# Attention of eight sequences: when the scheduler hands TensorE the sums over the values

## The chip, the cores and the metric

The kernel runs on the 8 cores of one Trainium2 chip. Each core takes one of the 8 sequences of 1024 tokens and nothing passes between cores. The metric is the device time of the slowest core in microseconds. Before the change three runs gave 238.52, 239.14 and 241.14 us.

## The reference

Per sequence, with a width of 256 and 16 heads of 16, the output of the first sub-layer goes into the second:

```python
xn = layernorm(x) * ln_gamma + ln_beta
q, k, v = heads(xn @ Wq + bq), heads(xn @ Wk + bk), heads(xn @ Wv + bv)
q, k = apply_rope(q), apply_rope(k)
scores = einsum('bhid,bhjd->bhij', q, k) / sqrt(16)
scores = scores * mask + (1.0 - mask) * -1e9        # causal
out = softmax(scores) @ v                           # (L, 16 * 16)
x = layernorm(x + (x + out @ Wo + bo))
x_prev = x one token earlier (zeros for the first)
xr, xk = mu_r * x + (1 - mu_r) * x_prev, mu_k * x + (1 - mu_k) * x_prev
ffn = sigmoid(xr @ W_r.T) * (square(relu(xk @ W_k.T)) @ W_v.T)
x = layernorm(x + ffn)
```

## The kernel before, in words

**Stages.** A prologue normalises x, turns it, projects q and k, rotates them and cuts them into bf16 parts that are stacked over 96 rows, so that one bf16 product has the accuracy of fp32. Attention then runs in 12 stages: the tokens 0 to 511, 512 to 767 and 768 to 1023, each for 4 groups of 4 heads. Stage n has two passes.

**First pass** (`max` steps). TensorE writes scores with the queries in the rows (L1047, banks 0 to 2) and VectorE takes the maximum of each row (L731 on the diagonal, L734 elsewhere). When a stage's maxima are complete, VectorE splits them into three bf16 parts, TensorE turns them (`mturn`, L1057) and two DMAs carry them through HBM into three extra rows of the stack of queries (`mwrite`, `mload`), so that the second pass subtracts them within its product.

**Second pass.** A *unit* is one tile of 128 keys against all queries of the stage. A `weights` step makes the scores of one bank with the keys in the rows (L1075: two heads of 256 queries, or one of 512, or four of 128), in turn in banks 3 to 5, and ScalarE takes the exponential of that bank into one of four buffers `probs` (L914). Units on the diagonal are then cut by GpSimd (`cut`, L608). A `pv` step multiplies the values with these weights (L1097) and adds into bank 6. Its stationary operand is 128 by 32 in fp32 and each of the four heads has its own 32 columns of TensorE; the trace has two records for each such fp32 product, 8 for a step. A unit wider than 256 queries has two `pv` steps (a, b). After a stage's last unit ScalarE copies bank 6 out (`osum`, L923), TensorE turns it (`oturn`, L1110) and VectorE divides (`onorm`, L782, L784).

**Feed-forward.** Five blocks e = 0 to 4 of 2, 2, 2, 1 and 1 tiles of 128 tokens follow as their attention gets complete: `aturn` (L1122), `oproj` (L986), layer norm on VectorE and GpSimd, `yturn` (L1135), `kproj` (L1144), `rproj` and `kv` (both L986). "Dense product" below is one of `oproj`, `kproj`, `rproj`, `kv`: 8 matmul records of 256 columns for a block of two tiles. L986 and L1144 are helpers or lines shared by several of them, told apart by the weights' names.

**What sets the order.** Every engine works through its instructions strictly as they are written. `attention_order()` (L105) writes them: a clock `now` runs with costs set down in the code (microseconds of every step), and at each turn TensorE gets the first thing that its rules find ready: a turn of maxima, a first-pass bank, a `pv` piece, a `weights` bank, a dense step. `cut[U]` is the time at which the weights of unit U are there by this reckoning. The other engines' lists follow from the same loop, and so do the SyncE queue's transfers. The real engines then wait by semaphores only: a first-pass product for the read of its bank three banks earlier, a `weights` product likewise for ScalarE's read three banks earlier and for the `pv` of the unit four earlier (the buffer), a `pv` for its weights.

Of the kernel before, what the change touches and what calls it, by code (L numbers as in the profile page):

```python
# [77 lines left out]
def second_pass_units(t0, t1):  # L78

    before, diagonal = list(range(t0)), list(range(t0, t1))  # L80
    order = before[:1]
    for j in range(max(t0, t1 - t0)):
        order += diagonal[j:j + 1] + before[1 + j:2 + j]
    return [(j, max(0, j - t0) * P, j >= t0) for j in order]
# [3 lines left out]
UNITS = [(n, *u) for n, (t0, t1, g) in enumerate(STAGES) for u in second_pass_units(t0, t1)]  # L88
WIDTH = [(STAGES[n][1] - STAGES[n][0]) * P - o for n, j, o, _ in UNITS]
FIRST_UNIT = [min(U for U, u in enumerate(UNITS) if u[0] == n) for n in range(NS)]  # L90
LAST_UNIT = [max(U for U, u in enumerate(UNITS) if u[0] == n) for n in range(NS)]
# [3 lines left out]
PIECES = [(U, k) for U in range(len(UNITS)) for k in range(2 if WIDTH[U] > CH // 2 else 1)]  # L95
# [9 lines left out]
def attention_order():  # L105
# [3 lines left out]
    steps, now = [], 30.0  # L109
# [5 lines left out]
    item, entry, piece = 0, 0, 0  # L115
    s1_read, s2_read, cut = [], [], {}
# [11 lines left out]
    def feed_forward(e):  # L128
# [7 lines left out]
            (("ff", e), "DVE", 0.6), (("z", e), "DVE", 0.6), (("moments2", e), "DVE", 0.9),  # L136
            (("rdev2", e), "POOL", 1.2), (("ln2", e), "DVE", 0.7), (("out", e), "SP", 0.5))]

    def in_turn(step):

        return (step[0], step[1] - 1 if len(step) == 2 else None) not in ahead

    while item < len(items) or piece < len(PIECES) or chains or feed < NE:

        for chain in chains:
            while chain[1] and chain[1][0][1] != "PE" and chain[0] <= now and in_turn(chain[1][0][0]):
                step, engine, us = chain[1].pop(0)
                ahead.discard(step)
                free[engine] = max(free[engine], chain[0]) + us
                chain[0] = free[engine] + (2.3 if engine == "SP" else 0.15)  # L150
                steps.append(step)
                opened.difference_update({banks.get((kind, step[1])) for kind in READ_BY if READ_BY[kind] == step[0]})
                if step[0] == "mload":
                    shifted[step[1]] = chain[0]
                if step[0] == "cut":
                    cut[step[1]] = chain[0]
                if step[0] == "onorm":
                    normed[step[1]] = chain[0]
        chains = [c for c in chains if c[1]]

        if feed < NE and normed[READY[feed]] <= now and not any(c[1][-1][0] == ("out", BEFORE.get(feed)) for c in chains):
            chains.append([now, feed_forward(feed)])
            ahead |= {step for step, *_ in chains[-1][1]}
            feed += 1
        waiting = [c for c in chains if c[1] and c[1][0][1] == "PE" and c[0] <= now and in_turn(c[1][0][0])]
        turns = [c for c in waiting if c[1][0][0][0] == "mturn"]
        over = item == len(items) and not any(step[0] == "mturn" for c in chains for step, *_ in c[1])
# [12 lines left out]
        elif item < len(items) and s1_open and all(stacks[u][STAGES[n][2]] <= now for u in range(STAGES[n][0] // CT + 1)):  # L180
# [7 lines left out]
            if i == len(ITEMS[n]) - 1:  # L188
                chains.append([free["DVE"], [(("highest", n), "DVE", 0.1), (("split", n), "DVE", 0.5), (("mturn", n), "PE"),
                                             (("mrow", n), "DVE", 0.2), (("mwrite", n), "SP", 0.3), (("mload", n), "SP", 0.3)]])  # L190
        elif piece < len(PIECES) and cut.get(PIECES[piece][0], 1e9) <= now:
            U, k = PIECES[piece]
            steps.append(("pv", U, k))
            now += WIDTH[U] / (2 if WIDTH[U] > CH // 2 else 1) * HG / 2300
# [6 lines left out]
        elif (entry < len(ENTRIES) and (len(s2_read) < N2 or s2_read[-N2] <= now)  # L201
              and shifted[UNITS[ENTRIES[entry][0]][0]] <= now
              and (ENTRIES[entry][0] < RING or LAST_PIECE[ENTRIES[entry][0] - RING] < piece)):
            U, heads = ENTRIES[entry]
# [21 lines left out]


STEPS, DENSE_BANK = attention_order()


# [968 lines left out]
```

How the kernel before makes its waits and increments, by code:

```python
                def write_part(n, u, part):  # L440
                    made = (s_high, s_middle, s_low)[part][n]
                    if n == "q":
                        sp.wait_ge(made, 2 * u + 2)
                        sp.dma_start(q_dram[u, part].rearrange("c p t -> p c t"), parts["q"][:, u, part])\
                          .then_inc(s_written[u], 16)
                    else:
                        s0, number = KPART.index(part), KPART.count(part)
                        for c in range(2):
                            sp.wait_ge(made, 2 * u + c + 1)
                            sp.dma_start(k_dram[u, s0:s0 + number, c].rearrange("s p t -> p s t"),
                                         parts["k"][:, u, part, c].unsqueeze(1).to_broadcast([P, number, CH]))\
                              .then_inc(s_written[u], 16)
# [1 line left out]
                def load_stacks(u, g):  # L454
                    heads = slice(g * HG, (g + 1) * HG)
                    sp.wait_ge(s_written[u], WRITTEN)
                    sp.dma_start(k_st[0:STACK, heads, tokens(u)],
                                 k_dram[u].rearrange("s c (r h) t -> (s c r) h t", h=H)[:, heads, :])\
                      .then_inc(s_stack[u][g], 16)
                    for s0, number in QRUNS:
                        sp.dma_start(q_st[s0 * DH:(s0 + number) * DH, heads, tokens(u)],
                                     q_dram[u, 0:number].rearrange("s c (r h) t -> (s c r) h t", h=H)[:, heads, :])\
                          .then_inc(s_stack[u][g], 16)
```

## Time and profile before

| | |
|---|---|
| runs | 238.52, 239.14, 241.14 us (median 239.14) |
| profiled execution, slowest core (1) | span 238.1 us, first to last instruction |
| all cores in it | 230.1 to 238.1 us |
| medians of the two dies | 234.7 and 234.6 us, clock 0.918 and 0.919 |
| busy on core 1 | PE 204.2, DVE 173.7, ACT 111.3, POOL 70.1 us |

The profiled execution is known by its span; what lies around the span is not shown, and the fastest timed run is 0.4 us above it, the median 1.0 us. A matmul's record lasts from its start until its result is written, so records overlap: the pace of TensorE is the distance of the starts. Clock is the share of 2.4 GHz that was granted. PE is TensorE's matmul, PEld its weight load, DVE VectorE, ACT ScalarE, POOL GpSimd, SPq the SyncE queue.

### The profile page before, as it was taken

How to read it: one execution, taken by the hardware profiler on the slowest of the kernel's cores; microseconds unless marked ns; L12 is line 12 of the kernel's file. 1: busy time of each engine (PE TensorE's matmuls, PEld its weight loads, DVE VectorE, ACT ScalarE, POOL GpSimd, SP SyncE). 2: the span in 40 equal slices, each digit the busy share in tenths (PEclk: the TensorE clock that was granted, in tenths of full speed). 3: DMA queues.
4: the chain of work that ended last, by engine and by line, in shares of the span. 5: the costliest groups of instructions: out<-in, count | busy, mean ns of one | idle time of the engine just before them, and what ended most of it. 6: DMA issues, size and time to landing. Idle time of an engine off the chain costs nothing.

```text
span 238.1 us, 4422 instructions; the slowest of 8 cores (230.1 to 238.1 us)
## 1 busy us (share of the span) xinstructions
PE 204.2 (86%) x1454; PEld 113.4 (48%) x1454; DVE 173.7 (73%) x548; ACT 111.3 (47%) x218; POOL 70.1 (29%) x100
## 2 busy tenths in 40 slices
PE   7499881997798499799999999999999999979680
PEld 7454431662223155344454456445545666457660
DVE  0675998489968379998998888997887704544833
ACT  2030752153153266383675545666566587633120
POOL 2360629638024135623410202420120302302102
PEclk9857996599659689999999999999999999999677
DMA  5991568997299900000000000000000010100011
GB/s 151 291 199 37 188 211 169 194 216 260 90 176 180 180 8 5 3 5 2 1 5 3 3 0 6 0 3 2 0 5 0 5 45 0 48 0 3 0 44 44
DMA packets 17183, 16.58 MB, mean 70 GB/s; under 512 B 1816, under 2 KB 16649, under 8 KB 17161
## 3 DMA queue, kind: packets, MB, share of 16 engines
q1 hardware_dynamic: 17161, 16.30, 29.0%
q8 instruction: 12, 0.20, 0.4%
q14 instruction: 10, 0.08, 0.1%
HBM read 10.33 MB, written 5.87 MB: 68 GB/s over the span
## 4 chain that ended last, share of the span: by engine, by line
PE 54%; DVE 25%; DMA 9%; issue 5%; ACT 2%; SPq 2%; POOL 2%; POOLq 0%; DVEq 0%; ACTq 0%
PE bank L1097 12%; PE bank L1075 11%; PE bank L1047 10%; PE bank L986 10%; DVE junk L731 5%; DMA max_rows<-mturn 5%; DVE mx L734 4%; PE bank L1144 4%; PE bank L978 2%; DMA x_sb<-in_x 2%; DVE stats L639 2%; DVE mulc L663 1%; DVE rot_k L670 1%; DVE muls L663 1%; DMA q_stack<-max_rows 1%
## 5 line engine op out<-in xcount | busy, mean ns | idle before, releaser
L914 ACT ACTIVATE probs<-bank 128x512 f32<-128x512 f32 (+1 forms) x148 | 76.3, 592 | 43.6 <-PE bank L1075 43.0
L731 DVE CUSTOM_DVE_ANT_0 junk<-bank,causal 128x128 bf16<-128x128 f32 (+3 forms) x128 | 56.3, 485 | 14.6 <-PE bank L1047 14.2
L1047 PE MATMUL bank<-k_stack,q_stack 96*128 96x512 bf16 (+3 forms) x192 | 55.6, 353 | 2.8 <-DVE mx L731 1.6
L1075 PE MATMUL bank<-q_stack,k_stack 99*128 99x256 bf16 (+3 forms) x288 | 50.3, 284 | 4.3 <-DMA q_stack<-max_rows 3.2
L608 POOL TENSOR_SCALAR_AFFINE_SELECT probs<-probs 128x512 f32<-128x512 f32 x32 | 20.4, 645 | 90.4 <-ACT probs L914 90.4
L1097 PE MATMUL bank<-probs,v_padded 128*32 128x256 f32 (+2 forms) x640 | 45.7, 373 | 1.4 <-POOL probs L608 1.1
L734 DVE TENSOR_REDUCE mx<-bank 128x1 f32<-128x512 f32 x64 | 41.5, 683 | 5.6 <-PE bank L1047 5.6
L1075 PEld LDWEIGHTS bank<-q_stack,k_stack 99*128 99x128 bf16 x288 | 24.0, 99 | 26.4 <-issue 10.4
L1047 PEld LDWEIGHTS bank<-k_stack,q_stack 96*128 96x128 bf16 x192 | 17.9, 103 | 28.8 <-issue 14.7
L1097 PEld LDWEIGHTS bank<-probs,v_padded 128*32 128x32 f32 x640 | 14.3, 109 | 19.7 <-issue 16.7
L986 PE MATMUL bank<-w_v,xnT 128*128 128x256 f32 x32 | 10.7, 465 | 6.8 <-ACT v_padded L876 5.2
L531 POOL TENSOR_SCALAR vare<-mv 128x2 f32<-128x2 f32 (+2 forms) x12 | 2.3, 192 | 42.9 <-DVE mv L644 42.7
L923 ACT ACTIVATE osum<-bank 128x256 f32<-128x256 f32 (+1 forms) x12 | 5.5, 455 | 18.9 <-PE bank L1097 18.9
L834 DVE SCALAR_TENSOR_TENSOR z<-r_sb,bank 128x512 f32<-128x512 f32 (+1 forms) x5 | 2.9, 579 | 13.2 <-PE bank L986 13.2
L986 PEld LDWEIGHTS bank<-w_v,xnT 128*128 128x128 f32 x32 | 6.6, 229 | 10.6 <-issue 7.5
L1144 PE MATMUL bank<-xk,w_kk 128*128 128x256 f32 (+1 forms) x40 | 9.7, 406 | 2.1 <-DVE xk L823 2.1
L978 PE MATMUL bank<-xnT,w_k 128*128 128x512 f32 x16 | 9.6, 758 | 1.1 <-ACT xnT L858 1.1
L731 DVE DVE_READ_ACCUMULATOR2_ANT mx<- 128x1 f32 x128 | 10.5, 82 | 0.0
L1144 PEld LDWEIGHTS bank<-xk,w_kk 128*128 128x128 f32 x40 | 7.9, 245 | 3.0 <-DVE xk L823 2.5
L986 PE MATMUL bank<-w_r,xr 128*128 128x256 f32 x32 | 8.9, 428 | 0.0
L534 POOL TENSOR_TENSOR rdev<-vare,exponent 128x2 f32<-128x2 f32 (+2 forms) x12 | 8.5, 705 | 1.0
L864 ACT ACTIVATE parts_k<-rot_k 128x512 bf16<-128x512 f32 x4 | 2.5, 630 | 12.8 <-DVE rot_k L669 10.6
(93 smaller groups left out, 247.9 us busy)
## 6 DMA issues: line engine op xcount, KB each, us to landing
k_stack<-k_parts SPq DMA_DIRECT2D x8, 384.0 KB, 7.5
k_parts<-parts_k SPq DMA_DIRECT2D x4, 384.0 KB, 7.1
q_parts<-parts_q SPq DMA_DIRECT2D x6, 256.0 KB, 2.3
q_stack<-q_parts SPq DMA_DIRECT2D x8, 192.0 KB, 7.7
x_sb<-in_x SPq DMA_DIRECT2D x2, 512.0 KB, 6.6
k_parts<-parts_k SPq DMA_DIRECT2D x4, 256.0 KB, 4.8
q_stack<-q_parts SPq DMA_DIRECT2D x8, 128.0 KB, 8.1
out<-zo SPq DMA_DIRECT2D x3, 256.0 KB, 2.2
```

The lines of the kernel that those rows point to most:

```text
L534: pool.tensor_tensor(rdev[:, n, 0:tiles], vare[:, n, 0:tiles], exponent[:, 0:tiles], ALU.pow)\
L608: pool.affine_select(out=tile, in_=tile, compare_op=ALU.is_ge, fill=0.0, base=0, pattern=[[0, HG], [1, P]], channel_multiplier=-1).then_in ...
L731: ins = dve.tensor_tensor_reduce(junk[:, slot, k * w:(k + 1) * w], scores, causal[:, CH - w:], 1.0, LOWEST, ALU.add, ALU.max, dst)
L734: ins = dve.tensor_reduce(dst, scores, AX.X, ALU.max)
L914: act.activation(probs[:, U % RING, heads[0]:heads[-1] + 1, 0:w], banks[S2_BANKS[i % N2]][:, 0:w * len(heads)] .rearrange("p (h t) -> p h ...
L923: act.activation(osum[:, n % 2, 0:w], banks[ACC][:, 0:w], ACT.Identity).then_inc(s_osum, 1)
L978: ins = pe.matmul(bank[:, :], w_sb[n][:, k, c * P:(c + 1) * P], xnT[:, u, k, :], start=(k == 0), stop=(k == KC - 1))
L986: ins = pe.matmul(bank[:, t * D:(t + 1) * D], src[:, k, t * P:(t + 1) * P], w_sb[w][:, k, :], start=(k == 0), stop=(k == KC - 1))
L1047: ins = pe.matmul(banks[S1_BANKS[slot]][:, k * w:(k + 1) * w], q_st[0:STACK, g * HG + h, t * P:(t + 1) * P], k_st[0:STACK, g * HG + h, hal ...
L1075: ins = pe.matmul(banks[S2_BANKS[i % N2]][:, k * w:(k + 1) * w], k_st[0:STACK + SHIFT, g * HG + h, j * P:(j + 1) * P], q_st[0:STACK + SHIF ...
L1097: ins = pe.matmul(banks[ACC][VW * h:VW * (h + 1), o + part * w:o + (part + 1) * w], v_pad[:, j, g * HG + h, :], probs[:, U % RING, h, part ...
L1144: ins = pe.matmul(bank[:, m * width(e):(m + 1) * width(e)], w_sb["kk"][:, k, m * P:(m + 1) * P], turned(xk, e)[:, k, :], start=(k == 0), s ...
```

## The change

A `pv` piece that opens a pair of units, counted from the first unit of its stage, is no longer taken when its own weights are there: it waits until those of the unit behind it are there too, by the planner's clock. Pieces that go on with a pair, and the last unit of a stage, are taken as before.

```diff
+    def run_ready(piece):
+
+        U = PIECES[piece][0]
+        if cut.get(U, 1e9) > now:
+            return False
+        first = min(V for V in range(len(UNITS)) if UNITS[V][0] == UNITS[U][0])
+        begun = (U - first) % 2 == 1 or piece and PIECES[piece - 1][0] == U
+        return begun or U == LAST_UNIT[UNITS[U][0]] or cut.get(U + 1, 1e9) <= now
...
-        elif piece < len(PIECES) and cut.get(PIECES[piece][0], 1e9) <= now:
+        elif piece < len(PIECES) and run_ready(piece):
```

No instruction is added or removed. Lines behind the new function are 9 further down in the changed kernel (L1097 is L1106 there). The 80 `pv` steps stand in 66 groups of neighbours before, and in 53 now. The order below is that of the instructions, with bank and buffer numbers left out.

**TensorE, between the end of stage 0's second pass and the start of stage 1's** (`mparts` is the turn of maxima, `osum` that of stage 0's sums; L1075 with 128x512 is stage 1's first weights, which wait for its maxima's DMA). Before:

```order
L1047 MATMUL bank<-k_stack,q_stack 128x512
L1097 MATMUL bank<-probs,v_padded 32x128 x4
L1057 MATMUL bank<-ident,mparts 48x128
L1047 MATMUL bank<-k_stack,q_stack 128x512
L1075 MATMUL bank<-q_stack,k_stack 128x512 x2
L1047 MATMUL bank<-k_stack,q_stack 128x512 x2
L1075 MATMUL bank<-q_stack,k_stack 128x512 x2
L1047 MATMUL bank<-k_stack,q_stack 128x512
L1075 MATMUL bank<-q_stack,k_stack 128x384
L1110 MATMUL bank<-ident,osum 128x128 x4
```

and with the change:

```order
L1056 MATMUL bank<-k_stack,q_stack 128x384
L1106 MATMUL bank<-probs,v_padded 32x128 x4
L1056 MATMUL bank<-k_stack,q_stack 128x384
L1056 MATMUL bank<-k_stack,q_stack 128x512
L1066 MATMUL bank<-ident,mparts 48x128
L1119 MATMUL bank<-ident,osum 128x128 x4
L1056 MATMUL bank<-k_stack,q_stack 128x512 x3
L1084 MATMUL bank<-q_stack,k_stack 128x512 x2
L1056 MATMUL bank<-k_stack,q_stack 128x512
L1084 MATMUL bank<-q_stack,k_stack 128x512 x2
L1084 MATMUL bank<-q_stack,k_stack 128x384
```

Three first-pass banks and the turn of stage 0's sums stand between the turn of maxima and stage 1's first weights, where one first-pass bank stood.

**TensorE, stages 10 and 11, from the turn of block 2's attention to the first sums of stage 11.** Before:

```order
L1122 MATMUL bank<-ident,oattn 128x128 x4
L1075 MATMUL bank<-q_stack,k_stack 128x256 x4
L1097 MATMUL bank<-probs,v_padded 32x256 x4
L1075 MATMUL bank<-q_stack,k_stack 128x256 x2
L986 MATMUL bank<-w_r,xr 128x256 x4
L1097 MATMUL bank<-probs,v_padded 32x256 x8
L1075 MATMUL bank<-q_stack,k_stack 128x256 x6
L986 MATMUL bank<-w_vv,ka 128x256 x4
L1097 MATMUL bank<-probs,v_padded 32x256 x4
L1075 MATMUL bank<-q_stack,k_stack 128x256 x6
L1110 MATMUL bank<-ident,osum 128x128 x2
L1097 MATMUL bank<-probs,v_padded 32x256 x4
```

and with the change:

```order
L1131 MATMUL bank<-ident,oattn 128x128 x4
L1084 MATMUL bank<-q_stack,k_stack 128x256 x8
L995 MATMUL bank<-w_o,atT 128x256 x4
L1106 MATMUL bank<-probs,v_padded 32x256 x4
L1106 MATMUL bank<-probs,v_padded 32x128 x4
L1106 MATMUL bank<-probs,v_padded 32x256 x8
L1084 MATMUL bank<-q_stack,k_stack 128x256 x14
L1106 MATMUL bank<-probs,v_padded 32x256 x8
```

Here x8 of L1075 is four banks and x14 is seven banks. With the change seven banks of weights follow one another without another product between them; before, never more than three do in this piece, and `rproj` and `kv` of block 1 stand between them.

**VectorE, behind the last sums over the values** (y, z and zo of 128x512 or two times 128x256 belong to block 2, those of 128x256 alone to blocks 3 and 4). Before:

```order
L795 TENSOR_TENSOR y<-x_sb,bank 128x256
L639 BN_STATS stats<-y 128x6
L644 BN_AGGR mv<-stats 128x2
L653 TENSOR_SCALAR y<-y,mv,rdev 128x256
L795 TENSOR_TENSOR y<-x_sb,bank 128x256
L639 BN_STATS stats<-y 128x6
L644 BN_AGGR mv<-stats 128x2
L653 TENSOR_SCALAR y<-y,mv,rdev 128x256
L834 SCALAR_TENSOR_TENSOR z<-r_sb,bank 128x512
L813 TENSOR_TENSOR dx<-y1T 128x2x128
L841 SCALAR_TENSOR_TENSOR z<-z,y 128x512
```

and with the change:

```order
L793 TENSOR_TENSOR oattn<-bank,orec 128x2x64
L843 SCALAR_TENSOR_TENSOR z<-r_sb,bank 128x512
L850 SCALAR_TENSOR_TENSOR z<-z,y 128x512
L648 BN_STATS stats<-z 128x6 x2
L653 BN_AGGR mv<-stats 128x2 x2
L662 TENSOR_SCALAR zo<-z,mv,rdev 128x256 x2
L804 TENSOR_TENSOR y<-x_sb,bank 128x256 x2
L648 BN_STATS stats<-y 128x6
L653 BN_AGGR mv<-stats 128x2
L648 BN_STATS stats<-y 128x6
```

Block 2's last three operations and its layer norm stand ahead of the first residual sum of blocks 3 and 4; before they stood behind. On the SyncE queue the write of block 0's output moves ahead of the transfers of the maxima of stages 10 and 11.

## Rows read from the trace of the kernel before

**Rows 1.** The page: TensorE's busy time, and the chain that ended last.

```profile
PE 204.2 (86%) x1454; PEld 113.4 (48%) x1454; DVE 173.7 (73%) x548; ACT 111.3 (47%) x218; POOL 70.1 (29%) x100
...
PE 54%; DVE 25%; DMA 9%; issue 5%; ACT 2%; SPq 2%; POOL 2%; POOLq 0%; DVEq 0%; ACTq 0%
```

**Rows 2.** Busy us by stretch: PE, PEld, DVE, ACT, POOL, clock, DMA, GB/s.

```profile
80.00:181.40 101.40, 97.56 (x866) 49.08 (x866) 89.31 (x280) 60.90 (x120) 26.41 (x38) 0.97 0.05 10
181.40:210.00 28.60, 28.03 (x265) 16.80 (x263) 12.25 (x40) 20.07 (x39) 5.19 (x10) 1.00 0.06 20
210.00:238.10 28.10, 17.69 (x74) 14.55 (x74) 14.52 (x43) 5.89 (x14) 3.85 (x10) 0.83 0.06 19
```

**Rows 3.** Timeline of PE: start, us, line, names, shapes, count.

```profile
101.73 0.38 PE L1047 MATMUL bank<-k_stack,q_stack 96*128 96x512 bf16 x1
101.95 0.88 PE L1075 MATMUL bank<-q_stack,k_stack 99*128 99x512 bf16 x2
...
106.44 0.39 PE L1047 MATMUL bank<-k_stack,q_stack 96*128 96x512 bf16 x1 [0.38 <-DVE mx L734]
106.75 0.64 PE L1097 MATMUL bank<-probs,v_padded 128*32 128x256 f32 x8
...
198.30 0.64 PE L1097 MATMUL bank<-probs,v_padded 128*32 128x256 f32 x8
198.88 0.83 PE L1075 MATMUL bank<-q_stack,k_stack 99*128 99x256 bf16 x6
```

**Rows 4.** L1097 by source: idle of its engine before it, us, times.

```profile
  issue: 16.7, 59
```

**Rows 5.** Timeline of PE around the first wait of stage 1's second pass.

```profile
77.07 0.39 PE L1047 MATMUL bank<-k_stack,q_stack 96*128 96x512 bf16 x1
80.67 1.04 PE L1075 MATMUL bank<-q_stack,k_stack 99*128 99x512 bf16 x2 [3.21 <-DMA q_stack<-max_rows]
...
83.95 1.06 PE L1110 MATMUL bank<-ident,osum 128*128 128x128 f32 x4
```

**Rows 6.** Busy time by stretch behind that wait.

```profile
80.00:85.00 5.00, 4.33 (x13) 2.25 (x14) 2.00 (x5) 2.66 (x5) 0.63 (x1) 0.50 0.69 143
```

**Rows 7.** Timeline of PE in the last stages.

```profile
182.12 0.83 PE L1075 MATMUL bank<-q_stack,k_stack 99*128 99x256 bf16 x6
...
201.06 1.89 PE L986 MATMUL bank<-w_o,atT 128*128 128x256 f32 x8
202.89 1.07 PE L1097 MATMUL bank<-probs,v_padded 128*32 128x256 f32 x16
203.89 0.83 PE L1075 MATMUL bank<-q_stack,k_stack 99*128 99x128 bf16 x8
...
204.98 0.88 PE L1075 MATMUL bank<-q_stack,k_stack 99*128 99x256 bf16 x4 [0.25 <-ACT probs L914]
...
208.91 1.07 PE L1097 MATMUL bank<-probs,v_padded 128*32 128x256 f32 x16
```

**Rows 8.** Timeline of ACT there, weights of two heads each.

```profile
185.35 0.38 ACT L923 ACTIVATE osum<-bank 128x256 f32<-128x256 f32 x1 [1.23 <-PE bank L1097]
185.63 2.63 ACT L914 ACTIVATE probs<-bank 128x512 f32<-128x512 f32 x5
...
204.32 4.85 ACT L914 ACTIVATE probs<-bank 128x512 f32<-128x512 f32 x9 [2.19 <-PE bank L1075]
```

**Rows 9.** Timeline of DVE after the last sum over the values.

```profile
215.21 0.42 DVE L795 TENSOR_TENSOR y<-x_sb,bank 128x256 f32<-128x256 f32 x1 [2.68 <-PE bank L986]
...
222.68 0.75 DVE L639 BATCH_NORM_STATS2 stats<-z 128x6 f32<-128x256 f32 x2
...
224.92 0.74 DVE L653 TENSOR_SCALAR zo<-z,mv,rdev 128x256 f32<-128x256 f32 x2 [0.71 <-POOL rdev L534]
...
235.44 0.41 DVE L653 TENSOR_SCALAR zo<-z,mv,rdev 128x256 f32<-128x256 f32 x1 [1.04 <-POOL rdev L534]
```

**Rows 10.** Timeline of PE there.

```profile
222.48 3.85 PE L1144 MATMUL bank<-xk,w_kk 128*128 128x128 f32 x16 [1.62 <-DVE xk L823]
```

## The prediction

> **What bounds the kernel now.** The first view is the page's busy time and chain [rows 1]: TensorE is busy 204.2 of 238.1 us and has 54% of the chain, VectorE 25%, DMA 9%. A mean over a span hides stages, so the second view is busy time by stretch [rows 2]. From 80 us to the last maximum at 181.4 us TensorE is busy 97.6 of 101.4 us at clock 0.97 and VectorE 89.3: both are nearly full, TensorE a little more. From there to the last sum over the values at 210 us TensorE is busy 28.0 of 28.6, VectorE only 12.3, ScalarE 20.1. The last 28.1 us are a chain of short operations with idle time on all engines. Ahead of 80 us the start is bound by transfers and by the first row maxima; it ends in a wait of TensorE for the first maxima of stage 1, 3.21 us, until 80.67 us [rows 5].
>
> **The switch to the narrow products and back.** The starts in the timeline tell TensorE's pace. A product of 512 bf16 columns takes 0.22 us to the next one (101.73 to 101.95), but 0.31 when a `pv` follows (106.44 to 106.75) [rows 3]. A `pv` of 256 columns alone takes 0.58 us to what follows (198.30 to 198.88) [rows 3], two together 1.00 (202.89 to 203.89) [rows 7]. So a piece costs 0.42 to 0.43, and a group 0.15 at its end and 0.09 at its start: about 0.25 us a group. The idle time of the weight load that goes with it, 16.7 us over 59 groups, is 0.28 a time [rows 4]. This is the only thing that the change can save; the work itself stays.
>
> **The sum, part by part**, on core 1, the slowest.
>
> *Groups.* 66 become 53, 13 fewer. By the written order one lies ahead of the wait at 80 us, where TensorE waits anyway: 0. Seven lie between there and the first weights of stage 10, five behind. 12 x 0.25 = 3.0 us less. Bounds: 0 (if what waits next takes it all) and 3.4 (12 x 0.28).
>
> *The wait at 80 us.* Its end is set by a DMA, which the change does not move: SyncE's queue is the same up to there. With the change two more first-pass banks and the turn of stage 0's sums stand ahead of it, and VectorE makes their two maxima while it waits. At clock 0.50, which holds from 80 to 85 us [rows 6], they cost 2 x 0.44 (twice the 0.22 of rows 3) and 0.86 (the 1.06 of the turn less 0.2 by which records overlap) [rows 5] = 1.7 us; at full clock 0.9. I take 1.3 us less. TensorE's idle stretch gets shorter by as much, and the clock may then not fall: the 4.3 busy us from 80 to 85 would take half. At most 1.5 us less, since VectorE has its own work from 85 us on; I take 0.3.
>
> *The last two stages.* Here is what the change costs. Before, from the first weights of stage 10 (182.12 us plus one bank, 182.34) [rows 7] to the last sum (208.91 plus 1.07) it is 27.6 us, and five dense products are spread among the weights. With the change `kv` of block 0 and `kproj` and `rproj` of block 1 come earlier, one `pv` and a turn too, and `kproj` of block 2 comes in from the end. A dense product is 1.73 us (201.06 to 202.89, less the 0.09 of the following `pv`) [rows 7]. What leaves is 3 x 1.73 + 0.43 + 0.15 = 5.8 us; it is work done earlier and costs the same there. `kproj` of block 2 adds 1.73.
> Four banks of weights without anything else between them meet the ring of three: the first of a row starts at 203.89, ScalarE takes it from 204.32, and the fourth starts at 204.98, 1.09 us behind the first [rows 7, 8], where three take 0.66. ScalarE reads one bank per 0.5 us (five in 2.63, one taking 0.6) [rows 8]. With these figures I went along the changed order. The turn of block 2's attention and four banks behind three others: `oproj` waits for ScalarE's copy, about 1.1 us. The seven banks ahead of the two sums: the seventh can start only when the fourth is read, 1.2 us. The ends of stages 10 and 11, where a `pv` follows its own last weights at once: 0.4 and 1.1. One at the head of stage 10: 0.2. Together 4.0 us of waits. Before, going along the same stretch, 0.75 are left. So 3.25 us more, and with the 1.73 of `kproj` the stretch gives back 5.0 of what the groups bring.
> The Trainium skill ("TensorEngine Tiling (Array Packing)", PSUM Bottleneck) says that packing products onto parts of the array quickens TensorE but not the emptying of PSUM, which can become the limit. Taken as a limit on rate alone it would not bind here and the 3.25 us would fall away (3.2 us less than my sum); taken as a limit of the ring it is what the rows show.
>
> *After the last sum.* Before, the first residual sum of blocks 3 and 4 is at 215.21, 5.2 us behind the last sum over the values [rows 9]. With the change `rproj` and `kv` of block 2 stand ahead of the turns of blocks 3 and 4 (3.5 us instead of the 1.8 of `kproj`), and its three last operations and layer norm ahead of the residual sums on VectorE: moments to normalised output is 222.68 to 225.66, 3.0 us, most of it a wait for GpSimd [rows 9]. Followed through: `kv` ends at +3.9, z at +5.3, its norm at +8.3, the two residual sums at +9.1, and both norms at +12.1; then `kproj` of block 3 starts at +13.2, where it starts at +12.5 now (222.48) [rows 10]. From there both orders are the same, 13.4 us to the last write-out [rows 9, 10]. 0.7 us more; bounds -1.7 (only the `kproj` that leaves this stretch counts) and 2.5 (the norm's 3.0 us come in nearly full).
>
> *The middle, 80 to 182 us.* The rows before show no such order, so the cost is bounded: below by 0 (first-pass banks stand between the weights nearly everywhere), above by 3 us, as much as the last stages lose; VectorE, 89.3 of 101.4, gets about 4 us of block 0's and block 1's operations on top and loses 1.3. I take 0.6, near the lower end, since a wait for ScalarE there costs what is shown in rows 7 only where four banks meet.
>
> *SyncE's queue.* Block 0's output goes ahead of the transfers of the maxima of stages 10 and 11. Its norm is ahead of them on VectorE too, so it does not hold them; those maxima are wanted ten steps later: 0.
>
> Sum: -3.0 - 1.3 - 0.3 + 3.25 + 1.73 + 0.7 + 0.6 = +1.7 us. On the span of 238.1 this is 239.8; the runs stand 0.4 to 3.0 above that span, the median 1.0. I go by the median: 239.14 + 1.7 = 240.8 us.
>
> **The rivals.**
> *A, the groups' gain survives (faster).* If stages 10 and 11 hide their waits, as they would if ScalarE ran ahead, the 3.25 falls away, and if the clock stays up behind the wait at 80 us another 1.2 comes: 240.8 - 3.25 - 1.2 - 0.6 = 235.8 us. For it: ScalarE is idle 8.5 us of 28.6 in that stretch [rows 2], and all cores have that wait. Against: the ring of three gives a wait whenever four banks meet, however idle ScalarE is [rows 7, 8].
> *B, VectorE becomes the bound in the middle (slower).* Its first-pass maxima are interleaved with the feed-forward of blocks 0 and 1, which now fall into 80 to 182 us. It decides where VectorE's 12 us of slack in that stretch [rows 2] are not where they are needed: TensorE's queue is in order, a first-pass product waits for VectorE, and all behind it. Price: up to the 3 us of the bound instead of 0.6, and up to 1.5 us more at the end: 243.2, at the worst 244.7 us.
> *C, the group's price is no price.* If the 0.25 us is covered elsewhere and returns as waits, 3.0 come back: 243.8 us. Against it: TensorE goes from start to start without a wait in these rows.
> *D, all parts are small and cancel:* 239.1 us.
>
> **The numbers.** About 1% is what a measurement of this kernel tells from no change: 236.7 and 241.5 us are the bounds. Chances: my sum 0.45, A 0.17, B 0.20, C 0.05, D 0.13. Faster by over 1%: most of A, 0.15. Slower by over 1%: B, C and the upper part of my own sum, 0.35. Within 1%: 0.50. The range takes in the larger part of A and B: 236.3 to 243.9 us.
>
> **What would show it.** In the changed profile: the idle time of L1106's weight load with nothing shown over some 47 groups, some 3 us less than 16.7; the wait for the maxima's DMA near 80 us shorter by 1.3 us; the first weights of stage 10 near 185 us; weight loads of L1084 waiting for L923 some 4 us in the last two stages, against under 2; the residual sums of blocks 3 and 4 about 8 us behind the last sum. It is wrong if TensorE's waits for ScalarE do not grow, if VectorE fills up in the middle, or if the last stretch of 28 us gets shorter.

## The result: 247.85 us, slower than forecast

| | before | after |
|---|---|---|
| median of the runs, us | 239.95 (238.52 to 241.14, 4 runs) | 247.85 (245.76 to 248.83, 4 runs) |
| ratio to before, 95% interval | | 1.030 (1.022 to 1.037) |
| span of core 1 in the profiled execution | 238.1 | 244.0 |
| spans of all cores | 230.1 to 238.1 | 237.7 to 245.8 |

The forecast was 240.8 us (236.3 to 243.9). The slowest core is now core 7; core 1 is shown, since the prediction was worked out on it. The page of core 1 after, in the lines that answer to [rows 1]:

```profile
PE 203.6 (83%) x1454; PEld 112.8 (46%) x1454; DVE 174.9 (72%) x548; ACT 110.2 (45%) x218; POOL 69.9 (29%) x100
PE 50%; DVE 26%; DMA 9%; issue 6%; ACT 3%; SPq 2%; POOL 2%; POOLq 0%; DVEq 0%; ACTq 0%
```

Only VectorE is busy longer, by 1.2 us, and TensorE lost 4 points of the chain: the time added is waiting. Busy time by stretch (columns as in [rows 2]) places it. The stretches are cut at the first weights of stage 1, the first weights of stage 10 and the end of the last sum over the values. The first of them, from stage 1 to stage 10, is called the middle below, and the second the last two stages. Before:

```profile
80.70:182.30 101.60, 98.43 (x876) 49.37 (x877) 90.02 (x282) 61.49 (x121) 26.41 (x38) 0.98 0.04 8
182.30:210.00 27.70, 27.13 (x255) 16.47 (x253) 11.53 (x36) 19.47 (x38) 5.19 (x10) 1.00 0.06 21
```

and after, with the five microseconds behind the wait at 80 us that answer to [rows 6]:

```profile
79.80:84.80 5.00, 4.95 (x18) 2.15 (x19) 2.82 (x5) 4.02 (x9) 0.63 (x1) 0.58 0.68 141
79.80:190.45 110.65, 103.32 (x903) 53.82 (x903) 93.33 (x292) 62.90 (x125) 27.07 (x40) 0.97 0.05 11
190.45:216.00 25.55, 23.36 (x233) 13.71 (x229) 9.39 (x24) 18.00 (x36) 4.32 (x8) 1.00 0.04 13
```

The middle takes 9 us more and TensorE is busy only 4.9 of them; it stood idle 3.2 us before and 7.3 now. VectorE is busy 93.3 of 110.65 us, less of its time than before (90.0 of 101.6). The waits of TensorE in that stretch (us in all, times, longest):

```profile
PE bank L995 <- DVE oattn L793: 2.3, 2, 1.6
PE bank L1084 <- DMA q_stack<-max_rows: 2.2, 1, 2.2
PE bank L1066 <- DVE mx L743: 1.6, 1, 1.6
PE bank L1119 <- ACT atT L941: 0.9, 1, 0.9
PE bank L1056 <- DVE mturn L781: 0.9, 2, 0.6
PE bank L1119 <- ACT y1T L946: 0.6, 1, 0.6
```

L995 `rproj` waiting for `oattn`, and L1119 (`oturn`) waiting for `atT` and `y1T`, have nothing to do with their own data: `rproj` 0 reads block 0, `oattn` is made of another stage's sums. What they share is the bank. While first passes run, the kernel has one spare bank (bank 7) for all dense products and for the turns `oturn`, `aturn` and `yturn`. In the timeline of TensorE:

```profile
133.70 0.38 PE L1056 MATMUL bank<-k_stack,q_stack 96*128 96x512 bf16 x1
135.03 0.41 PE L1119 MATMUL bank<-ident,osum 128*128 128x128 f32 x2 [0.94 <-ACT atT L941]
...
149.83 0.39 PE L1084 MATMUL bank<-q_stack,k_stack 99*128 99x256 bf16 x2
150.50 1.97 PE L1153 MATMUL bank<-xk,w_kk 128*128 128x256 f32 x8 [0.28 <-DVE oattn L793]
...
157.31 0.38 PE L1084 MATMUL bank<-q_stack,k_stack 99*128 99x256 bf16 x2
158.29 0.41 PE L1119 MATMUL bank<-ident,osum 128*128 128x128 f32 x2 [0.60 <-ACT y1T L946]
...
158.92 0.33 PE L1056 MATMUL bank<-k_stack,q_stack 96*128 96x384 bf16 x1
160.83 1.97 PE L995 MATMUL bank<-w_r,xr 128*128 128x256 f32 x8 [1.59 <-DVE oattn L793]
...
186.48 0.38 PE L1119 MATMUL bank<-ident,osum 128*128 128x128 f32 x2
187.58 1.96 PE L995 MATMUL bank<-w_r,xr 128*128 128x256 f32 x8 [0.72 <-DVE oattn L793]
```

Each of these five steps comes none to four banks of scores behind the step that used the spare bank before it, and that bank is not read yet. From start to start, less the pace of [rows 3], `oturn` 5 waits 1.1 us, `kproj` 0 0.45, `oturn` 7 0.8, `rproj` 0 1.75 and `rproj` 1 0.9: 5.0 us, and 4.9 to 5.0 on every core. Before, the same reading gives 0.5 us (`yturn` 0).

**The account.** The starts of all TensorE products, sorted to the written steps, give for core 1: work (each product at the pace of undisturbed ones), switch (0.15 + 0.09 us a group of `pv`), and what is left, waits, in us. The stretches run from start to start.

| stretch | before: time = work + switch + waits | after |
|---|---|---|
| first weights of stage 1 to those of 10 | 101.7 = 78.6 + 11.8 + 11.3 | 110.7 = 83.3 + 10.1 + 17.2 |
| to the start of the last `pv` | 27.0 = 22.7 + 2.7 + 1.5 | 24.9 = 18.8 + 1.5 + 4.5 |
| to the start of the last product | 20.8 = 12.7 + 0.2 + 8.0 | 20.7 = 10.9 + 0.2 + 9.6 |

With the change, on core 1: switching -2.9, work behind the first weights of stage 1 -1.0 (done ahead of them now), waits +10.5, of which 5.9 lie in the middle. Its span grew by 5.9 us, where +1.7 was forecast; core 7, now the slowest, is 1.8 us behind it, most of that a wait for the turn of maxima that is 1.1 us longer there.

### The profile page after: what moved, and what is told of

It is laid out like the page before. It is cut to its first block, busy times and chain, and to the rows that moved or that the text cites. A ratio compares the mean times of both kernels' runs of the same rounds, so it can differ in the third digit from the quotient of the medians.

```text
span 245.8 us, 4422 instructions; the slowest of 8 cores (237.7 to 245.8 us)
## 1 busy us (share of the span) xinstructions
PE 203.5 (83%) x1454; PEld 113.6 (46%) x1454; DVE 173.5 (71%) x548; ACT 110.4 (45%) x218; POOL 69.6 (28%) x100
## 4 chain that ended last, share of the span: by engine, by line
PE 48%; DVE 24%; DMA 14%; issue 6%; ACT 3%; SPq 2%; POOL 2%; POOLq 0%; DVEq 0%; ACTq 0%
PE bank L1106 12%; PE bank L1084 11%; PE bank L995 10%; PE bank L1056 9%; DVE junk L740 6%; DMA max_rows<-mturn 5%; DVE mx L743 4%; PE bank L1153 4%; DMA x_sb<-in_x 3%; DMA q_stack<-max_rows 2%; DMA q_stack<-q_parts 2%; DVE stats L648 2%; ACT probs L923 2%; DMA q_parts<-parts_q 1%; POOL rdev L543 1%
## 5 line engine op out<-in xcount | busy, mean ns | idle before, releaser
L923 ACT ACTIVATE probs<-bank 128x512 f32<-128x512 f32 (+1 forms) x148 | 76.9, 599 | 47.9 <-PE bank L1084 47.0
L1056 PE MATMUL bank<-k_stack,q_stack 96*128 96x512 bf16 (+3 forms) x192 | 56.8, 357 | 4.4 <-DVE mx L740 1.4
L1084 PE MATMUL bank<-q_stack,k_stack 99*128 99x256 bf16 (+3 forms) x288 | 52.9, 292 | 5.4 <-DMA q_stack<-max_rows 3.9
L1106 PE MATMUL bank<-probs,v_padded 128*32 128x256 f32 (+2 forms) x640 | 42.3, 366 | 1.0 <-ACT probs L923 1.0
L1084 PEld LDWEIGHTS bank<-q_stack,k_stack 99*128 99x128 bf16 x288 | 23.9, 101 | 28.7 <-issue 9.6
L1056 PEld LDWEIGHTS bank<-k_stack,q_stack 96*128 96x128 bf16 x192 | 18.4, 105 | 28.6 <-issue 13.1
L1106 PEld LDWEIGHTS bank<-probs,v_padded 128*32 128x32 f32 x640 | 15.3, 108 | 18.4 <-issue 13.9
L995 PE MATMUL bank<-w_v,xnT 128*128 128x256 f32 x32 | 10.6, 462 | 4.7 <-ACT v_padded L885 4.0
L987 PE MATMUL bank<-xnT,w_k 128*128 128x512 f32 x16 | 9.0, 716 | 4.6 <-ACT xnT L867 4.6
L791 DVE RECIPROCAL orec<-bank 128x8 f32<-128x8 f32 (+1 forms) x12 | 2.6, 218 | 13.2 <-PE bank L1119 13.2
L995 PE MATMUL bank<-w_r,xr 128*128 128x256 f32 x32 | 10.0, 469 | 2.3 <-DVE oattn L793 2.3
L995 PEld LDWEIGHTS bank<-w_v,xnT 128*128 128x128 f32 x32 | 6.5, 224 | 8.2 <-issue 6.1
L995 PEld LDWEIGHTS bank<-w_r,xr 128*128 128x128 f32 x32 | 7.2, 236 | 4.4 <-issue 3.2
```

Of the source, the lines that this page charges most:

```text
L923: act.activation(probs[:, U % RING, heads[0]:heads[-1] + 1, 0:w], banks[S2_BANKS[i % N2]][:, 0:w * len(heads)] .rearrange("p (h t) -> p h ...
L987: ins = pe.matmul(bank[:, :], w_sb[n][:, k, c * P:(c + 1) * P], xnT[:, u, k, :], start=(k == 0), stop=(k == KC - 1))
L995: ins = pe.matmul(bank[:, t * D:(t + 1) * D], src[:, k, t * P:(t + 1) * P], w_sb[w][:, k, :], start=(k == 0), stop=(k == KC - 1))
L1056: ins = pe.matmul(banks[S1_BANKS[slot]][:, k * w:(k + 1) * w], q_st[0:STACK, g * HG + h, t * P:(t + 1) * P], k_st[0:STACK, g * HG + h, hal ...
L1084: ins = pe.matmul(banks[S2_BANKS[i % N2]][:, k * w:(k + 1) * w], k_st[0:STACK + SHIFT, g * HG + h, j * P:(j + 1) * P], q_st[0:STACK + SHIF ...
L1106: ins = pe.matmul(banks[ACC][VW * h:VW * (h + 1), o + part * w:o + (part + 1) * w], v_pad[:, j, g * HG + h, :], probs[:, U % RING, h, part ...
```

## The experiments

Milestones of every kernel, medians over the 8 cores, in us from the first weights of stage 1 (that point itself, in the first column of times, from the start of the core's span). `pv` and last product are taken at their ends here. These stretches are freer of the scatter of the start than the runs are.

| kernel | groups | start to first weights of 1 | to weights of 10 | to last `pv` | to last product | runs' ratio to before (95%) |
|---|---|---|---|---|---|---|
| before | 66 | 77.1 | 102.0 | 129.7 | 150.4 | 1 |
| after | 53 | 79.2 | 110.8 | 136.3 | 157.5 | 1.030 (1.022 to 1.037) |
| e1_moved | 36 | 77.1 | 101.0 | 129.6 | 149.6 | 0.999 (0.996 to 1.003) |
| e2_apart | 54 | 78.0 | 119.8 | 146.1 | 166.6 | 1.059 (1.053 to 1.065) |
| e3_rule_first | 64 | 77.8 | 94.6 | 125.9 | 152.1 | 241.91 us, 2 runs |
| e4_rule_last | 59 | 76.9 | 106.9 | 132.4 | 153.0 | 1.010 (1.006 to 1.015) |
| e5_after_early | 53 | 77.4 | 108.8 | 134.3 | 155.7 | 1.020 (1.014 to 1.027) |
| e6_before_early | 66 | 77.9 | 104.7 | 132.3 | 152.9 | 1.011 (1.007 to 1.015) |
| e7_before_light | 66 | 78.3 | 98.7 | 126.3 | 146.4 | 0.980 (0.974 to 0.985) |
| e8_moved_light | 36 | 77.9 | 95.0 | 123.6 | 144.1 | 0.970 (0.964 to 0.976) |
| e9_after_spread | 53 | 78.2 | 108.4 | 134.5 | 155.3 | 1.015 (1.011 to 1.019) |
| e10_moved_mid | 44 | 76.4 | 101.6 | 129.2 | 149.3 | 0.995 (0.993 to 0.998) |
| e11_priced | 72 | 78.0 | 103.8 | 130.8 | 151.6 | 1.012 (1.006 to 1.018) |
| e12_after_priced | 60 | 76.0 | 106.6 | 131.4 | 152.4 | 1.005 (1.002 to 1.008) |
| e13_after_late | 54 | 78.6 | 103.2 | 132.7 | 153.8 | 1.015 (1.007 to 1.024) |
| e14_after_light | 53 | 77.6 | 107.0 | 132.5 | 153.5 | 1.013 (1.005 to 1.020) |

### Is it the holding back?

**e1_moved**: the finished order of before, with only `pv` steps moved, so that all pairs stand together.

```diff
+        mine = [s for s in steps if s[0] == "pv" and s[1] == U]
+        goal = steps.index(("pv", U + 1, 0))
...
+        before = [s for s in steps[:goal] if s not in mine]
+        steps = before + mine + steps[goal:]
```

> The order before with one edit to the finished list: the pieces of a pair's first unit are moved back to stand ahead of the second unit's, no further than a weights bank that needs their buffer. 36 groups instead of 66, every other step where it was. H (holding back itself costs: later sums, waits for ScalarE and buffers): the waits take what the groups give or more, 239 to 245 us. R (holding back is cheap, what costs is the rest of the order that the planner writes around it, dense products and row maxima in other places): 30 groups at 0.25 us give 7.5 us where TensorE bounds, some of it taken by VectorE, so 233 to 236 us. If a group has no price at all: 240 us with no fewer idle us before the weight loads of L1097.

Measured: 239.86 us, no different from before. That lies in the range of H. Pairs alone, even 30 groups fewer, cost nothing, and they bring nothing either. On core 1 the middle is 100.9 = 78.2 + 6.2 + 16.5: 5.6 us of switching went, 5.2 us of waits came, all of it for maxima (8.2 for the next `max` step, 3.0 before). The weight loads' waits of that stretch:

```profile
PEld bank L1069 <- DVE mx L756: 6.2, 14, 0.8
PEld bank L1097 <- ACT probs L936: 5.1, 18, 0.5
```

L1069 is the first-pass product there; before it waits 3.4 us in 9 times for its maxima.

**e2_apart**: the order of after, in which each held-back piece is moved forward again to where its own weights are there.

```diff
+        for s in mine:
+            at = steps.index(s)
...
+            if earliest < at:
+                steps.insert(earliest, steps.pop(at))
```

> The changed order with the holding back undone in the finished list: the pieces of a pair's first unit go forward to where their own weights are ready by the planner's marks (behind the cut, or two products behind the last weights). 54 groups instead of 53, everything else as in the changed kernel. H: the loss of 8 us goes, 240 to 242 us. R: it stays, 246 to 249 us.

Measured: 253.93 us, 6 us worse than after and outside both ranges. `pv` steps now wait 8.7 us in the middle (1.2 in after). The holding back is therefore not what the changed kernel loses by: its other steps are placed for it. With e1, where holding back alone costs nothing, this puts the loss into the rest of the order that the planner writes around the rule.

**e3_rule_first** and **e4_rule_last**: the rule for stages 0 to 3 alone, and from stage 8 on.

```diff
+        if not (UNITS[U][0] < 4):
+            return True
```

(`>= 8` in the other.)

> The rule only in stages 0 to 3 (64 groups). R: the order after them is planned anew all the same; here kproj and rproj of block 0 come only behind the first weights of stage 10, so the middle has 2 dense products less than before and the last two stages 2 more: the middle shorter by 3.5 us, the last stages longer, in all 238 to 243 us. H: 12 of 32 pairs are held, a third of the loss, 242 to 243 us.

> The rule only in stages 8 to 11 (59 groups), the stages with more units. R: kv of block 0 and kproj of block 1 come ahead of stage 10 as in part in the changed kernel: 242 to 246 us. H: the waits of stages 8 to 11, which measured 2 to 3 us more in the last two stages, come in full: 243 to 245 us. The first weights of stage 7 at the same place as before in both.

Measured: 241.91 (2 runs, not told from before) and 241.70 us, 1.0% slower. Neither holds the loss of 3%; the rule on stages 4 to 7 alone was not run. e4 lies just under both of its ranges. Its middle is 4.9 us longer than before: on core 1 3.0 us more work, 1.0 less switching and 3.1 more waits, 1.1 of them `rproj` 0 at the spare bank. In e3 the middle is only 94.6 us, since just 73.9 us of work fall into it on core 1, and the part behind the last `pv` takes 26.2 us instead of 20.7. How much dense work the planner puts where changes by many microseconds with a rule on four early stages.

### Is it the spare bank?

**e5_after_early** and **e6_before_early**: in the orders of after and of before, the operations on VectorE and ScalarE that empty the spare bank are taken up to two maxima or one exponential earlier in their queues.

```diff
+    for step in [s for s in steps[:over] if s[0] in ("onorm", "y", "atT", "y1T")]:
...
+        steps.insert(goal, steps.pop(at))
```

> The changed kernel with one edit to the finished list: while first passes run, VectorE's reads of the spare bank (onorm, y) stand up to two row-maxima steps earlier on its queue and ScalarE's (atT, y1T) one bank of weights earlier; TensorE's order is unchanged. B (the loss in the middle is that dense steps meet the one spare bank, bank 7, before it is read: 4.5 us of waits at oturn, kproj, rproj): 3 to 4.5 us come back, 243.5 to 245 us, and the waits of 1.75 and 0.88 us ahead of rproj go below 0.5. V (the loss is VectorE's load): the waits only move, 247 to 249 us.

> The kernel before with the same edit. B: it has only 0.5 us of such waits, so 239 to 240.5 us. V: the same. If it lost, the edit itself would cost and e5 would have to be read with that.

Measured: 244.68 and 241.51 us. The changed kernel gains (middle -2.0 us), the kernel before loses (middle +2.7), though the edit is the same: before had hardly a wait for the bank, and an earlier reader holds other work up (core 4: 5.4 us of waits for `max` instead of 3.1, 2.1 at `pv` instead of 1.1). The time of e5 is in the range of B, but one of its signs failed: the waits ahead of `rproj` stayed at 1.7 and 0.9 us. Only those at `oturn` 5 and 7 and `kproj` 0 got shorter, and the five together went from 5.0 to 3.6 us on core 1.

**e9_after_spread**: five dense steps of after, with the step that reads each, a few places further back.

```diff
+for fill, reader, behind in ((("oturn", 5), ("onorm", 5), ("max", 8, 15)),
+                             (("kproj", 0), ("relu", 0), ("max", 9, 15)),
+                             (("oturn", 7), ("onorm", 7), ("max", 10, 6)),
+                             (("rproj", 0), ("gate", 0), ("max", 10, 9)),
+                             (("rproj", 1), ("gate", 1), ("pv", LAST_UNIT[9], 0))):
+    STEPS = later(STEPS, fill, reader, behind)
```

> The changed kernel with five dense steps of blocks 0 and 1, and the step that empties the spare bank after each, written a few steps further back: oturn 5 behind the maxima step max (8, 15), kproj 0 behind max (9, 15), oturn 7 behind max (10, 6), rproj 0 behind max (10, 9), rproj 1 behind the last pv of stage 9. All pv stay in place. In the changed kernel these five waited 1.1 + 0.45 + 0.8 + 1.75 + 0.9 = 5.0 us on core 1 for the spare bank. Theory B (the one spare bank is what the re-planned order loses to in the middle): these waits fall to under 1 us, the stretch from the first weights of stage 1 to those of stage 10 comes down from 110.8 us by 3 to 4.5, to 106.3 to 107.8, and the kernel to 243.5 to 245. Theory V (VectorE's pace sets the middle, whatever the dense steps do): the waits for the bank go, but waits for maxima take their place; the stretch stays within 1 us of 110.8 and the kernel at 247 to 248.

Measured: 243.40 us, half of the loss gone by the runs (3.0% to 1.5%), 2.2 of 7.1 us by the milestones. Of the waits for the bank 0.4 us are left on core 1; the waits of TensorE in the middle are now

```profile
PE bank L1101 <- DMA q_stack<-max_rows: 4.0, 1, 4.0
PE bank L1073 <- DVE mturn L798: 1.7, 3, 0.9
PE bank L1083 <- DVE mx L760: 1.6, 1, 1.6
PE bank L1073 <- DVE mx L757: 0.5, 2, 0.4
```

with no `oattn`, `atT` or `y1T` among these. Of the 4.6 us taken away 1.7 came back as waits for `max` and for the turn of maxima (3.7 + 2.2 in after, 5.1 + 2.5 here) and 0.4 at the weights, so the stretch got 2.4 us shorter, less than the 3 expected, while the runs (243.40 us) came out at the fast end of B. The bank is a cause, and not the only one.

### Is it VectorE?

**e7_before_light**, **e8_moved_light**, **e14_after_light**: VectorE reads 128 of the 512 keys of each row maximum off the diagonal, so the values differ.

```diff
-                                ins = dve.tensor_reduce(dst, scores, AX.X, ALU.max)
+                                ins = dve.tensor_reduce(dst, scores[:, 0:P], AX.X, ALU.max)
```

> The kernel before with less work on VectorE: off the diagonal the row maximum is taken over 128 of the 512 keys only, which leaves out part of the maximum. 64 such steps get some 0.4 us shorter, 25 us less of VectorE. V (VectorE and TensorE bound the middle together): TensorE's waits for the maxima and their turn in the middle, about 4 us, mostly go: 235 to 237 us. If TensorE alone bounds: 238 to 240 us.

> e1 (pairs moved together, 36 groups) with the same lighter VectorE as e7. G (a group has its price of 0.25 us and e1 lost it to VectorE, whose maxima TensorE then waited for 5 us longer): against e7 it gains what e1 did not, 4 to 7 us, 229 to 232 us. If holding back itself costs what the groups give (waits for ScalarE and buffers): as e7, 235 to 237 us.

> The order of the changed kernel, and of the row maxima off the diagonal only 128 of 512 keys read on VectorE (the values differ). The same edit took the kernel before from 240.0 to 234.4 us, and its stretch from the first weights of stage 1 to those of stage 10 from 102.0 to 98.7. Theory V (beyond the spare bank, what the changed order loses in the middle it loses to VectorE): the stretch falls by more than that, from 110.8 to 104 to 105.5, and the kernel to 239 to 240.5, under 5.5 us behind the kernel before with the same edit. Rival: the loss has nothing to do with VectorE, the stretch falls by 3.3 to 107.5 and the kernel to 241.5 to 242.5.

Measured: 234.38, 231.90 and 241.91 us. With less to do on VectorE the pairs gain: from e7 to e8 2.5 us by the runs, 3.7 in the middle, of 5.6 us of switching saved there. So the group's price is real, and in the kernel as it is VectorE's load takes back about half of it (the middle gains 1.0 us from before to e1, 3.7 from e7 to e8). The changed order's loss is another matter. Busy time of the middle in e14:

```profile
78.40:185.60 107.20, 102.87 (x903) 53.89 (x903) 69.33 (x292) 62.90 (x125) 27.16 (x40) 0.97 0.04 10
```

and in e7:

```profile
77.70:176.50 98.80, 97.69 (x877) 49.27 (x878) 65.63 (x283) 61.33 (x121) 26.37 (x38) 0.97 0.04 8
```

VectorE is idle a third of both, yet the changed order is 8.3 us longer there (8.8 with the full load) and the kernel 7.5 us (7.9). That is what the rival of e14's expectation said: the loss does not come from VectorE's load. TensorE's waits in e14 still hold those for the bank:

```profile
PE bank L995 <- DVE oattn L793: 1.5, 2, 0.8
PE bank L1119 <- ACT atT L941: 0.9, 1, 0.9
```

### Is it the dense work taken out of the last stages?

**e13_after_late**: e9, and on top of it eight dense products of blocks 0 to 2 from `kv` 0 on (its expectation counts nine), with the steps around them, put where before has them, with its banks.

```diff
+PLACES = {("kv", 0): 335, ("ff", 0): 335, ("z", 0): 338, ...
+STEPS = at_places(STEPS)
...
+DENSE_BANK.update(zip(list(DENSE_BANK)[-len(BANKS):], BANKS))
```

> The changed kernel as in the run with five steps put back (the loss by the spare bank taken out), and on top of it nine dense products of blocks 0 to 2 with the steps around them put back, from kv 0 on, to the places and the banks that they have in the kernel before: kv 0, kproj 1 and rproj 1 fall behind the first weights of stage 10 again, kproj 2 behind the last pv. The order of max, weights and pv stays that of the changed kernel. Theory L (the prediction's term for the last two stages: dense work that was taken from them left 3 us of waits bare, and kproj 2 0.7 us): from the first weights of stage 1 to those of stage 10 108.4 - 3.9 = 104.5 us, from there to the last pv 26.1 + 3.9 - 3 = 27, the kernel 243.4 - 3 = 240 to 240.7. Theory V (VectorE's maxima set the middle, dense work there is free): the first stretch stays at 107 to 108.4, the second grows by 1 to 4 us, the kernel at 244 to 247.

Measured: 243.38 us, the same as e9: slower than theory L said, and just under the range of V. The work went back (78.2 us of it in the middle on core 1, 22.3 in the last two stages), and the middle came down by 5.2 us (medians), as much as the work. But the last two stages kept their waits and took 29.5 us (medians), not 27; on core 1 28.8 = 22.3 + 1.8 + 4.8. On TensorE:

```profile
195.65 1.67 PE L1047 MATMUL bank<-w_r,xr 128*128 128x256 f32 x7
197.16 0.82 PE L1136 MATMUL bank<-q_stack,k_stack 99*128 99x256 bf16 x6
198.33 0.38 PE L1136 MATMUL bank<-q_stack,k_stack 99*128 99x256 bf16 x2 [0.34 <-ACT probs L975]
199.30 0.38 PE L1136 MATMUL bank<-q_stack,k_stack 99*128 99x256 bf16 x2 [0.60 <-ACT probs L975]
```

Five banks of weights in a row, right behind `rproj` 1, and the fourth and fifth wait for ScalarE. Another wait, 1.1 us at the head of stage 10, is that of a paired `pv` for GpSimd's `probs` of the diagonal. It is the closed-up groups that put four and five banks in a row; the dense product ahead of them does not help. e1, whose dense work is that of before, has 3.1 us of waits there too, e10, where stages 9 to 11 are untouched, 1.5 as before.

### A clock with the group's price, and pairs only where they pay

**e11_priced** and **e12_after_priced**: the planners of before and of after, with 0.25 us added to the time of a `pv` that opens a group.

```diff
+            now += 0.0 if last_pe(steps) == "pv" else 0.25
```

> The planner of before, without the rule, but with 0.25 us added to its clock of TensorE for each group of pv it opens, as measured. It writes 72 groups instead of 66, and a program with other due times. Theory R (the planner's due times are short of the switch's time, and what it writes then comes late or early at the engines): with the clock nearer to the chip's, waits in the middle shrink by 2 us or more although 6 groups more cost 1.5 us: 237 to 239. Rival: the order is as good as any other and the groups cost their price: 240.5 to 241.5.

> The planner of the changed kernel (with its rule) and 0.25 us added to its clock for each group of pv it opens: 60 groups instead of 53, and the dense steps fall in other places. Theory R and B together (the loss is not in the rule but in where the dense steps fall): the stretch from the first weights of stage 1 to those of stage 10 comes down by 3 us or more from 110.8, and the kernel to 241 to 244. Rival, the rule itself costs whatever the clock says: 247 to 249.

Measured: 241.62 us (1.2% slower) and 240.80 us (0.5% slower). The same rule that lost 3% loses 0.5% with another clock, and with that clock the kernel with the rule is not behind the one without it. In e12 none of the five waits for the spare bank is left on core 1; the one new there is 1.0 us, at `yturn` 0. That the planner's times are short of the switch is not what holds before back: its waits did not shrink (11.7 in the middle, 11.3 before).

**e10_moved_mid**: e1 restricted to stages 0 to 8, 44 groups.

```diff
+        if UNITS[U][0] >= 9 or (U - FIRST_UNIT[UNITS[U][0]]) % 2 or U == LAST_UNIT[UNITS[U][0]]:
+            continue
```

> The order of before, in which only pv steps of stages 0 to 8 are moved so that two units' first passes follow one another (44 groups instead of 66); stages 9 to 11 are word for word those of before. Theory G (a group opened costs 0.25 us, but between stages 1 and 10 the saving is taken back by waits for VectorE's maxima, as in the kernel with all pairs moved, where 5.5 us of switching went and 5 us of waits for max came): the stretch from the first weights of stage 1 to those of stage 10 is 101 to 101.5 us (before 102.0), the rest as before, the kernel at 238.5 to 239.5, a ratio of 0.996 to 1.000. If the groups' price comes through where nothing behind them moves: 22 groups by 0.25 are 5.5 us, and the kernel is at 234 to 235. Theory H (holding a unit's first pass back costs by itself): above 241.

Measured: 238.75 us, ratio 0.995 (0.993 to 0.998), the fastest of the kernels that leave nothing out, as theory G said. The middle gains 0.4 us: 4.6 us of switching against 4.5 us of waits for maxima and weights on core 1. The other 0.6 us of the milestones lies behind the last `pv`, where both orders are the same, so that part of the gain has no cause shown here.

## Why the prediction was wrong, step by step

**The step that failed** is that of the middle: "it is work done earlier and costs the same there", with 0.6 us of waits taken between bounds of 0 and 3. The work did cost the same (83.3 - 78.6 = 4.7 us more in the middle, 3.9 + 1.8 less behind). The waits were +5.9 us on core 1, beyond the upper bound, and no rival reached the 247.85 us that were measured; the slowest was 244.7. The bound came from the ring of three for weights, in the last stages; the resource that ran out in the middle was another, the one spare bank of the dense products, 5.0 us of waits against 0.5. It stood in none of the rows because before nearly never waited for it. The written order of the changed kernel would have shown the risk: the five steps that waited stand none to four banks of scores behind the last user of the spare bank, every other user in the middle eight or more. (Standing close is not enough: before, `rproj` 0 is three banks behind and does not wait.) e9 shows that it is worth 2.2 us net by the milestones. The first weights of stage 10 came at 190.5 us instead of near 185.

**The groups.** -3.0 forecast, -2.9 in the account. The row that answers to [rows 4] is

```profile
  issue: 14.7, 49
```

2.0 us less over 10 recorded times fewer, 0.2 a time. The price held; that it would stay saved did not (e1: in the middle of core 1, 5.2 of 5.6 us came back as waits for maxima). Rival C, at 5%, was nearest to this, for a reason it did not name.

**The wait at 80 us.** -1.3 forecast. On core 1 it is 2.24 us instead of 3.21 [rows 5], and the clock behind it 0.58 instead of 0.50 [rows 6], with 4.95 us busy instead of 4.33: direction and size as said, there. But over the eight cores the same wait is between 1.0 and 3.4 us before, 0.7 and 3.6 in the changed kernel, and 0.4 and 4.1 in e1. By the medians over the cores, the first weights of stage 1 came at 76.4 to 78.3 us in the kernels that begin like before, and at 77.4 to 79.2 in those that begin like after. The transfer's scatter is larger than the term, so the agreement on core 1 is luck. On core 7, now the slowest, that point came 1.4 us later than before (79.7 and 78.3 us).

**The last two stages.** Waits +3.25 forecast, +3.0 measured; 27.6 to 25.6 us forecast, 27.0 to 24.9 measured. Places:

```profile
201.25 0.83 PE L1084 MATMUL bank<-q_stack,k_stack 99*128 99x256 bf16 x6
202.33 0.39 PE L1084 MATMUL bank<-q_stack,k_stack 99*128 99x256 bf16 x2 [0.25 <-ACT probs L923]
202.91 1.28 PE L1084 MATMUL bank<-q_stack,k_stack 99*128 99x256 bf16 x6 [0.18 <-ACT probs L923]
...
213.78 0.64 PE L1106 MATMUL bank<-probs,v_padded 128*32 128x256 f32 x8
215.38 0.64 PE L1106 MATMUL bank<-probs,v_padded 128*32 128x256 f32 x8 [0.97 <-ACT probs L923]
```

The seven banks and the last `pv` of stage 11 wait, as said (1.24 us over the seven, whose following `pv` starts at 204.12; 1.2 forecast; 1.18 at the `pv`, 1.1 forecast). One sign missed: the weight loads of L1084 wait 2.7 us for L923 in these stages, not some 4 (1.9 before); the waits are seen in full only in the starts. ScalarE was idle 7.55 of the 25.55 us, so the wait is of the ring and not of ScalarE's rate. This is the place where the Trainium skill ("TensorEngine Tiling (Array Packing)", PSUM Bottleneck) says that emptying PSUM can become the limit of packed products: read as a limit on rate it would have left out these 3 us, read as a limit on banks in flight the trace agrees. e13 adds that dense work put back among them does not hide them.

**After the last sum.** +0.7 forecast; from the last `pv` to `kproj` of block 3 12.5 to 13.1 us, medians. The residual sums stand where they were put, 8.3 us behind the end of the last sum (215.95), and TensorE's wait for their norm is the longest of the tail:

```profile
224.27 0.75 DVE L804 TENSOR_TENSOR y<-x_sb,bank 128x256 f32<-128x256 f32 x2
...
227.09 0.44 PE L1144 MATMUL bank<-ident,y 128*128 128x128 f32 x2 [4.51 <-DVE y L662]
```

**Rival B** had the right place and the wrong resource: VectorE did not become the bound there (e14).

**What stays open.** Of the 7.1 us between the first weights of stage 1 and the end, e9 gives back 2.2 and e13 another 1.5 by the milestones, which the runs do not show (1.015 for both). 3.4 us remain in e13, whose dense work from `kv` 0 on is placed as before: 1.2 in the middle, 1.8 in the last two stages, 0.4 behind. On core 1 that is 7.1 us of waits more for 2.6 us of switching saved. e1 pays 5.5 us of waits for 6.5 us of switching saved. By the step that waits, the middle of e13 on core 1 has 5.6 us at `max` (2.9 before), 4.7 at `weights` (3.6), 2.4 at the turns of maxima (2.0) and 2.1 at `pv` (1.0). Which of the moved steps make the difference was not taken apart further, so about half of the loss has no cause shown. Nor do the runs tell why all four other orders that the planner wrote (e3, e4, e11, e12) came out at or behind before; four are too few.

## What to carry to other kernels

Before costing moved work at its own duration, list what it needs besides an engine: with one bank for all dense products, each one moved closer to its neighbour can wait until the neighbour is read, and that wait is in no row of the kernel before. A saving of TensorE time beside an engine that is nearly full comes back as waits for that engine (e1): lighten that engine first, and even then only part of it stays (e8: 2.5 us of 6.5). Limiting the moves to some stages (e10) brought 0.5%, but on core 1 the middle still handed back 4.5 of 4.6 us. And a rule in a planner is judged by moving just the steps that it is about in a finished order (e1), since everything else that the planner then places differently can be worth several times the rule.

## What the runs showed that was not expected

- A wait of TensorE can name an operation that has nothing to do with its operands (`rproj` for `oattn`, 1.6 us). It is the reader of the bank.
- Reading a bank earlier is no free gain: the same edit took 2.0 us from the middle of one order (e5) and added 2.7 to that of another (e6).
- Reducing over a quarter of the keys took 24.4 us from VectorE's busy time in the middle (90.0 to 65.6) and shortened the stretch by only 3.3 us.
- The wait for the maxima's transfer near 80 us varies between cores and kernels from nothing to 5.7 us (e7, core 7), more than any term of this sum there.
